# Counting the edge matrix inside the message pass of a two-layer graph network

## The chip, the cores and the metric

The kernel runs on one core of a Trainium2 chip. The metric is the device time of one execution in microseconds. Engines are called as in the profile: PE (TensorE matmuls), PEld (its weight loads), DVE (VectorE), ACT (ScalarE), POOL (GpSimd), SP (SyncE, which here only issues DMAs).

## The reference, cut to what matters

There are 12,500 nodes of 128 features and 412,500 edges, sorted by destination, with 32 attributes each.

```python
# layer 0: messages over the edges
h   = concat([x[row], edge_attr], -1) @ W1 + b1          # 160 -> 256
h   = gelu(layernorm(h, g1, be1))
msg = h @ W2 + b2                                         # 256 -> 128
agg = segment_sum(msg, col, num_segments=x.shape[0])
u   = gelu(layernorm(concat([x, agg], -1) @ Wu + bu, gu, beu)) + x
x   = layernorm(x + u)
# layer 1, twice: graph convolution with norm = dinv[src] * dinv[dst]
h   = relu(batchnorm(segment_sum((h @ W)[src] * norm, dst) + b))
```

The convolutions use the same edges twice. Where the destinations of a stretch of edges lie close together, the kernel multiplies with a dense matrix that holds how often each source occurs for each destination: the counts. Building these counts is what is moved here.

## The kernel before

**Tiling.** Edges come in groups of 1024 (8 tiles of 128), `G` = 404 groups. `RING` = 4: buffers are held for four groups, and the loops run over four groups a turn, 101 turns. A step for group `s` has `k = s % 4`; k = 0 and 2 are the even steps, k = 1 and 3 the odd ones.

**Message pass** (`message_pass`, from about 190 to 4275 us). SP loads for each group the indices, the edge attributes transposed (`ea_t`) and plain (`ea_n`). POOL gathers for each tile 128 rows of the node table with one indirect DMA (L510, `msg_rows`), eight a group. PE multiplies the attributes with `wm` (L526, `msg_ps_e`): four tiles' attributes lie in one 128-row tile, and `wm` has for each of the four a version that is zero outside its 32 rows. An f32 matmul has two records in the profile. Chunks of two tiles share a double buffer, so chunk c waits until DVE's join has taken chunk c - 2. DVE joins rows and product (L569, four times a group), computes the variance and an inverse root by Newton steps for two groups at once, makes the one-hot of destinations (L623), scales half of the tiles (L632) and shifts the other half (L642) after ACT has multiplied it (L736). ACT applies GELU (L745, four a group). PE sums by destination (L538, `msg_ps_sum`), chunks 0 and 1 of group s - 3 and chunks 2 and 3 of group s - 4 within step s. DVE adds the sum to a window of 64 nodes (L439), which ACT's queue loads from and stores to memory (L433, L426).

**Order in a step.** Each engine runs its own queue in order; semaphores tie them. PE: edge chunks 0, 1; segment sum of s - 4, chunks 2, 3; edge chunks 2, 3; segment sum of s - 3, chunks 0, 1. DVE: join 0, (even: root work; odd: a scale), join 1, the window add of s - 4, one-hot, join 2, join 3, variance, then in even steps the end of the root, four scales and two shifts. ACT: odd steps multiply, store of s - 4, load of s - 3, GELU of s - 2; even steps store, multiply, load, GELU. The store waits for DVE's add, the load for the store's landing.

**Codes** (`edge_codes`, to 4315 us): DVE computes for 2112 tiles the row of the source in its block (`row_of`) and a code of block and destination slot (`code`), one number for each edge.

**Counting** (`count_edges`, 4318 to 5628 us, 96 steps of 22 tiles). For each tile DVE compares a ramp with `row_of` (L872, 128x128) and with `code` (L874, 128x1089, f16 to bf16). PE multiplies the two marks, three matmuls of 363 columns, and adds up two tiles in PSUM (L888). ACT evicts the 1089 columns of each pair of tiles in one instruction (L899), and SP stores the counts of 11 pairs (L910). The convolutions read them later.

Of the kernel before, what the change touches and what calls it, by code (L numbers as in the profile page):

```python
# [23 lines left out]
F32 = mybir.dt.float32  # L24
# [43 lines left out]
FAR = -1.0e6  # L68

# [14 lines left out]
def ring_steps(engine, n, step):  # L84


    for k in range(RING):
        step(k, 0, k)
    with engine.Fori(1, n // RING) as i:
        for k in range(RING):  # L90
            step(i * RING + k, i, k)

# [20 lines left out]
class Shape:  # L113
    def __init__(self, n_nodes, n_groups):
# [11 lines left out]
        self.NCH = self.NT // CH_B  # L126

# [30 lines left out]
def prepare(nc, sh, a, m):  # L158

    with ExitStack() as ctx:  # L160
# [79 lines left out]
        def _(pool):  # L240
# [6 lines left out]
            nc.gpsimd.memset(m["wm"][:, :, :], 0.0).then_inc(made, 1)  # L247

        @block.vector
        def _(dve):  # L250
# [25 lines left out]
            dve.wait_ge(made, 3)  # L276
# [15 lines left out]
            for q in range(QK):  # L292
                r = slice(q * ED, (q + 1) * ED)
                link(nc.vector.tensor_tensor(m["wm"][r, q, 0:H], w1e[r, :], m["g1b"][r, :], ALU.mult))
# [3 lines left out]
            for q in range(QK):  # L298
                r = slice(q * ED, (q + 1) * ED)
                nc.vector.tensor_scalar(m["wm"][r, q, H:TV], prods[r, 2 * ED:3 * ED], 1.0 / H, None,  # L300
                                        ALU.mult).then_inc(folded, 1)
# [15 lines left out]
            link(nc.vector.tensor_tensor(m["place_first"][:, :, :], dst_cols[:, :, :],  # L317
# [3 lines left out]
        def _(pe):  # L321
            pe.wait_ge(centred, 3)
            pe.wait_ge(made, 3)
# [91 lines left out]
def window_add(nc, ctx, sh, m, name, acc, width, summed, first, ps_sum):  # L415


    held = ctx.enter_context(nc.sbuf_tensor(f"{name}_window", [WIN, width], F32))
    win_in, win_out, added = semaphores(nc, m, "win", ["in", "out", "added"])

    def store(act, s):
# [4 lines left out]
        act.dma_start(acc[bass.ds(low, WIN), :], held[:, :]).then_inc(win_out, 16)  # L426

    def load(act, s):
# [4 lines left out]
        act.dma_start(held[:, :], acc[bass.ds(low, WIN), :]).then_inc(win_in, 16)  # L433

    def add(dve, s, k):
# [3 lines left out]
        nc.vector.tensor_tensor(held[:, :], held[:, :], ps_sum[k % 2][0:WIN, 0:width], ALU.add).then_inc(added, 1)  # L439
# [7 lines left out]
def message_pass(nc, sh, a, m):  # L447

    with ExitStack() as ctx:
        def sb(name, shape, dt=F32):  # L450
# [18 lines left out]
        ps_sum = [ctx.enter_context(nc.psum_tensor(f"msg_ps_sum{k}", [P, 512], F32)) for k in range(2)]  # L469

        ps_const = ctx.enter_context(nc.psum_tensor("msg_ps_const", [P, 512], F32))
        iota, be1 = ps_const[:, H:H + WIN], ps_const[:, 0:H]
# [4 lines left out]
         ones_set, held) = own = semaphores(  # L477
            nc, m, "msg", ["ea_done", "joined", "stat", "var_ok", "newton", "multiplied", "scaled", "activated",
                           "placed", "summed", "ones_set", "held"])
        store, load, add, stored, added, win_sems = window_add(nc, ctx, sh, m, "msg", m["acc"], HC, summed, RING,  # L480
                                                               ps_sum)
        block = ctx.enter_context(nc.Block())

        @block.sync
        def _(sp):
            def step(s, i, k):
# [10 lines left out]
            ring_steps(sp, sh.G, step)  # L497
# [1385 lines left out]
```

## Time and profile before

| | us |
|---|---|
| median of three timed runs | 9602.35 (9599.67 to 9613.1) |
| profiled execution | 9592.34 |
| its span, first to last instruction | 9590.6 |
| busy in the span: PE | 8143.0 |
| DVE | 5702.8 |
| POOL | 5279.7 |
| ACT | 3012.0 |

The span holds, in this order: preparation and node table to about 185 us, the message pass, the codes, the counting, the node update, and the two convolutions. Busy shares over the whole span mix these; the stretch from 1000 to 4200 us is the steady message pass, 4320 to 5600 us the steady counting. The granted TensorE clock was 0.945 of full speed over the span. A matmul's end is modelled, so records of PE can overlap; DVE's, ACT's and POOL's follow each other nearly end to end.

### The profile page before, as it was taken

The page shows a single profiled execution, that of the slowest core. Times are in us where ns is not written, and L with a number is a line of the kernel's source. Part 1 is how long each engine was busy: PE and PEld are TensorE (multiplying, and loading weights), DVE is VectorE, ACT ScalarE, POOL GpSimd, SP SyncE. Part 2 cuts the span into 40 slices and gives each one's busy share as a digit, 9 for nine tenths or more (in the row PEclk, how much of TensorE's full clock was granted, in tenths as well). Part 3 has the DMA queues.
Part 4 walks back from the last instruction along what each step waited for, and adds up shares of the span by engine and source line. Part 5 has one row for each costly group of instructions (what it writes and reads, how often), then busy time and mean ns, then how long its engine had stood idle before and what let it go on. Part 6 is the DMA issues. An engine that isn't in the chain of part 4 may idle for free. (4 is left out here: it accounts for less than half of the span.)

```text
span 9590.6 us, 175483 instructions
## 1 busy us (share of the span) xinstructions
PE 8143.0 (85%) x42333; PEld 4404.2 (46%) x42333; DVE 5702.8 (59%) x16860; ACT 3012.0 (31%) x4832; POOL 5279.7 (55%) x5564
## 2 busy tenths in 40 slices
PE   5888888888888888868888876999999489999982
PEld 3544445554554545534444453444444244444441
DVE  5888888888888888879999975111111221111114
ACT  2333333333333333329999953000000010000002
POOL 1777777777777777750000003766666256666650
PEclk8999999999999999989999998999999799999995
DMA  6666666666666666654555555877777477877783
GB/s 200 171 171 171 171 171 171 171 171 171 171 171 171 171 171 171 171 134 212 222 226 228 222 215 181 259 251 254 253 248 249 103 251 249 256 249 248 248 223 101
DMA packets 1010088, 1922.26 MB, mean 200 GB/s; under 512 B 242342, under 2 KB 843679, under 8 KB 996512
## 3 DMA queue, kind: packets, MB, share of 16 engines
q1 hardware_dynamic: 620614, 1075.64, 32.6%
q0 software_dynamic: 266496, 757.95, 29.2%
q10 hardware_dynamic: 122560, 83.43, 2.8%
q8 instruction: 222, 3.64, 0.2%
q14 instruction: 196, 1.61, 0.0%
HBM read 1535.57 MB, written 380.84 MB: 200 GB/s over the span
## 5 line engine op out<-in xcount | busy, mean ns | idle before, releaser
L987 POOL DMA_INDIRECT conv_rows<-conv_table,conv_idx x2304 | 2204.0, 957 | 2797.2 <-DMA conv_idx<-in_src 1753.8
L510 POOL DMA_INDIRECT msg_rows<-table,msg_idx x3232 | 3056.2, 946 | 987.9 <-issue 883.5
L1022 PE MATMUL conv_ps_dense<-conv_adj,split 128*128 128x484 bf16 x14112 | 3021.4, 373 | 143.1 <-DMA conv_adj<-counts 75.0
L526 PE MATMUL msg_ps_e<-wm,msg_ea_t 128*128 128x288 f32 x6464 | 1986.5, 448 | 574.2 <-DVE msg_rows L569 557.0
L1022 PEld LDWEIGHTS conv_ps_dense<-conv_adj,split 128*128 128x128 bf16 x14112 | 1350.3, 97 | 1687.5 <-issue 143.1
L526 PEld LDWEIGHTS msg_ps_e<-wm,msg_ea_t 128*128 128x128 f32 x6464 | 1198.3, 200 | 1298.9 <-DVE msg_rows L569 880.6
L538 PE MATMUL msg_ps_sum<-msg_hid,msg_onehot 128*64 128x257 f32 x6464 | 1609.6, 392 | 11.5 <-ACT msg_hid L745 11.5
L569 DVE TENSOR_TENSOR msg_rows<-msg_rows,msg_ps_e 128x576 f32<-128x576 f32 x1616 | 1213.7, 751 | 638.3 <-DMA msg_rows<-table,msg_idx 529.0
L1045 DVE TENSOR_TENSOR cols<-cols,conv_ps_dense 128x11 f32 x2112 | 353.4, 167 | 1931.9 <-DVE cols L1045 1300.2
L888 PE MATMUL count_ps<-count_marks,count_rows 128*128 128x363 bf16 x6336 | 1143.7, 320 | 204.5 <-ACT count_held L899 151.8
L899 ACT ACTIVATE count_held<-count_ps 128x1089 bf16<-128x1089 f32 x1056 | 1184.7, 1178 | 168.4 <-PE count_ps L888 164.7
L745 ACT ACTIVATE msg_hid<-msg_hid 128x512 f32<-128x512 f32 x1616 | 884.3, 618 | 971.3 <-DVE msg_hid L642 971.3
L538 PEld LDWEIGHTS msg_ps_sum<-msg_hid,msg_onehot 128*64 128x64 f32 x6464 | 832.0, 139 | 758.1 <-issue 337.8
L736 ACT ACTIVATE msg_hid<-msg_rows,msg_rstd 128x256 f32<-128x256 f32 x1616 | 685.8, 495 | 1527.5 <-DVE msg_rstd L617 1516.9
L1623 ACT ACTIVATE cols<-cols,colc 128x896 f32<-128x896 f32 x28 | 29.2, 1041 | 3503.5 <-DVE cols L1630 3503.5
L874 DVE TENSOR_SCALAR count_marks<-ramp,code 128x1089 bf16<-128x1089 f16 x2112 | 1059.9, 502 | 0.1
L888 PEld LDWEIGHTS count_ps<-count_marks,count_rows 128*128 128x128 bf16 x6336 | 534.8, 98 | 813.4 <-DVE count_marks L874 557.4
L632 DVE SCALAR_TENSOR_TENSOR msg_hid<-msg_rows,msg_rstd,msg_ps_const 128x256 f32<-128x256 f32 x1616 | 717.5, 476 | 7.1
L872 DVE TENSOR_SCALAR count_rows<-ramp,row_of 128x128 bf16<-128x128 f16 x2112 | 526.9, 249 | 35.0 <-PEq L144 2.7
L642 DVE TENSOR_TENSOR msg_hid<-msg_hid,msg_ps_const 128x512 f32<-128x512 f32 x808 | 533.4, 681 | 1.6 <-ACT msg_hid L736 1.3
L1045 DVE TENSOR_TENSOR cols<-cols,conv_ps_near 128x64 f32 x288 | 63.9, 222 | 745.5 <-PE conv_ps_near L1009 487.5
L623 DVE TENSOR_TENSOR msg_onehot<-msg_ps_const,place 128x512 f32<-128x512 f32 x404 | 274.1, 678 | 0.0
(212 smaller groups left out, 3277.0 us busy)
## 6 DMA issues: line engine op xcount, KB each, us to landing
conv_adj<-counts SPq DMA_DIRECT2D x1344, 423.5 KB
counts<-count_held SPq DMA_DIRECT2D x96, 2964.5 KB, 8.6
msg_ea_t<-in_ea_t SPq DMA_DIRECT2D x404, 128.0 KB
msg_ea_n<-in_ea_n SPq DMA_DIRECT2D x404, 128.0 KB
msg_rows<-table,msg_idx POOLq DMA_INDIRECT x3232, 3.3
conv_rows<-conv_table,conv_idx POOLq DMA_INDIRECT x2304
msg_window<-acc ACTq DMA_DIRECT2D x404, 64.2 KB
acc<-msg_window ACTq DMA_DIRECT2D x404, 64.2 KB
```

What stands on the lines that cost most here:

```text
L510: nc.gpsimd.indirect_dma_start(rows[:, k, t, :], None, m["table"], bass.IndirectOffsetOnAxis(idx[:, k * TG + t:k * TG + t + 1], axis=0)).t ...
L526: last = nc.tensor.matmul(ps_e[:, c % 2, j, 0:TV], ea_t[:, k, t // QK, :], m["wm"][:, t % QK, :], start=True, stop=True)
L538: ins = nc.tensor.matmul(ps_sum[k % 2][0:WIN, 0:HC], onehot[:, k, t, :], hid[:, k, t, :], start=(t == 0), stop=(t == TG - 1))
L569: nc.vector.tensor_tensor(r, r, ps_e[:, c % 2, :, 0:TV], ALU.add).then_inc(joined, 1)
L632: ins = nc.vector.scalar_tensor_tensor(out=hid[:, k, t, 0:H], in0=rows[:, k, t, 0:H], scalar=rstd[:, k % 2, t:t + 1], in1=be1, op0=ALU.mul ...
L736: ins = nc.scalar.activation(hid[:, k, t, 0:H], rows[:, k, t, 0:H], ACT.Identity, scale=rstd[:, k % 2, t:t + 1])
L745: nc.scalar.activation(h, h, ACT.Gelu).then_inc(activated, 1)
L874: nc.vector.tensor_scalar(marks[:, k, :], m["ramp"][:, :], code[:, bass.ds(n, 1)], None, ALU.is_equal).then_inc(marked, 1)
L888: last = nc.tensor.matmul(ps[:, bank, c, 0:MW], rows[:, k, :], marks[:, k, c * MW:(c + 1) * MW], start=(t % 2 == 0), stop=(t % 2 == 1))
L899: nc.scalar.activation(held[:, h, :, j * SLOTS:(j + 1) * SLOTS].rearrange("p (c b) s -> p c b s", c=3), ps[:, (h * SUB + j) % 2, :, 0:MW]. ...
L987: nc.gpsimd.indirect_dma_start(rows[:, r, t, :], None, m["conv_table"][layer], bass.IndirectOffsetOnAxis(idx[:, r * TG + t:r * TG + t + 1] ...
L1022: last = nc.tensor.matmul(ps_dense[k][:, 0:dense], m["split"][:, c * CH_B + b, q * D:(q + 1) * D], adj[:, n % A_RING, :, :, b * SW:(b + 1) ...
```

## The change

`count_edges` goes away. `edge_codes` runs ahead of the message pass, and the message pass counts 22 tiles (11 pairs) in each turn of four groups. 101 turns make 2222 tiles; the last 110 have the code -1, which marks nothing. The pairs of a turn are spread over its four steps as 3, 3, 3 and 2 (`PAIRS_OF`). The third pair of a step is marked at the step's end and counted by PE and evicted by ACT in the next step.

- The row marks of a turn are made by two DVE instructions (12 and 10 tiles) from a ramp in PSUM, in place of 22.
- Code marks stay one DVE instruction a tile, in four buffers.
- PE counts a pair as three matmul pairs into two PSUM banks in turn (before: two sets of three banks), and ACT evicts each 363 columns by itself, 33 a turn (before: 11 of 1089).
- To make room in PSUM the two segment sums share one bank, on its lower and upper 64 partitions; the window buffer is split in the same way.
- `wm` is one [128, 288] matrix without zeros, and the edge matmul takes only the 32 rows of its tile.
- The loop over the message pass is unrolled to eight groups (`double_ring_steps`), since two count buffers take turns. The step's arguments `h` and `at` name the buffer and its row in memory.

```diff
+CT = 2 * SUB
+MARKS = 4
+PAIRS_OF = ((0, 1, 2), (3, 4, 5), (6, 7, 8), (9, 10))
+ROW_BATCH = {0: (0, 12), 2: (12, 22)}
...
+        self.CN = n_groups // RING
...
-    held = ctx.enter_context(nc.sbuf_tensor(f"{name}_window", [WIN, width], F32))
+    both = ctx.enter_context(nc.sbuf_tensor(f"{name}_window", [P, width], F32))
+    held = [both[h * WIN:(h + 1) * WIN, :] for h in range(2)]
...
-        ps_sum = [ctx.enter_context(nc.psum_tensor(f"msg_ps_sum{k}", [P, 512], F32)) for k in range(2)]
-
+        ps_both = ctx.enter_context(nc.psum_tensor("msg_ps_sum", [P, 512], F32))
+        ps_sum = [ps_both[h * WIN:(h + 1) * WIN, 0:HC] for h in range(2)]
...
+        ps_count = ctx.enter_context(nc.psum_tensor("msg_ps_count", [P, 2, 512], F32))
+        row_marks = sb("msg_row_marks", [P, CT, P], BF16)
+        code_marks = sb("msg_code_marks", [P, MARKS, MB * SLOTS], BF16)
+        counts = sb("msg_counts", [P, 2, MB, SW], BF16)
...
+            def keep_counts(done, h, at):
+
+                sp.wait_ge(evicted, done * (3 * SUB))
+                carry(sp, m["went"][2])
+                sp.dma_start(m["counts"][h][bass.ds(at, 1), :, :].rearrange("o p w -> p (o w)"),
+                             counts[:, h, 0:sh.NT, :].rearrange("p b w -> p (b w)")).then_inc(counts_out[h], 16)
...
+                if k == RING - 1 and not isinstance(s, int):
+                    keep_counts(i, 1 - h, at if h else at - 1)
...
-                        last = nc.tensor.matmul(ps_e[:, c % 2, j, 0:TV], ea_t[:, k, t // QK, :], m["wm"][:, t % QK, :],
+                        r = slice(t % QK * ED, (t % QK + 1) * ED)
+                        last = nc.tensor.matmul(ps_e[:, c % 2, j, 0:TV], ea_t[r, k, t // QK, :], m["wm"][r, :],
                                                 start=True, stop=True)
...
-            def step(s, i, k):
+            def count(i, h, p):
+
+                pe.wait_ge(marked, i * CT + (2 * p + 2))
+                for c in range(3):
+                    n = 3 * p + c
+                    if n == 0:
+                        wait_for(pe, evicted, i * (3 * SUB))
+                    elif n >= 2:
+                        pe.wait_ge(evicted, i * (3 * SUB) + (n - 1))
+                    for j in range(2):
+                        last = nc.tensor.matmul(ps_count[:, n % 2, 0:MW], row_marks[:, 2 * p + j, :],
+                                                code_marks[:, (2 * p + j + 2 * h) % MARKS, c * MW:(c + 1) * MW],
+                                                start=(j == 0), stop=(j == 1))
+                    last.then_inc(counted, 1)
+
+            def step(s, i, k, h, at):
                 edge_part(s, i, k, (0, 1))
+                if k >= 1:
+                    count(i, h, PAIRS_OF[k - 1][2])
                 if not isinstance(s, int):
                     segment_sum(s - 4, k, (2, 3))
                 edge_part(s, i, k, (2, 3))
+                count(i, h, PAIRS_OF[k][0])
                 if not isinstance(s, int) or s >= 3:
                     segment_sum(s - 3, (k - 3) % RING, (0, 1))
+                count(i, h, PAIRS_OF[k][1])
...
-            def even_step(s, i, k):
+            def mark_rows(i, k):
+
+                first, last = ROW_BATCH[k]
+                if not (isinstance(i, int) and i == 0):
+                    dve.wait_ge(counted, i * (3 * SUB) - (3 * SUB - last // 2 * 3))
+                n = last - first
+                nc.vector.tensor_tensor(row_marks[:, first:last, :], ramp_row[:, None, :].broadcast_to([P, n, P]),
+                                        m["row_of"][:, bass.ds(i * CT + first, n)][:, :, None].broadcast_to([P, n, P]),
+                                        ALU.is_equal)
+
+            def mark_codes(i, h, p):
+
+                wait_for(dve, counted, i * (3 * SUB) + 3 * (p - 1))
+                for j in range(2):
+                    t = 2 * p + j
+                    nc.vector.tensor_scalar(code_marks[:, (t + 2 * h) % MARKS, :], m["ramp"][:, :],
+                                            m["code"][:, bass.ds(i * CT + t, 1)], None, ALU.is_equal).then_inc(
+                                                marked, 1)
+
+            def even_step(s, i, k, h):
                 pair = i * 2 + k // 2 - 1
                 join(s, i, k, 0)
                 root_shift(pair)
+                mark_rows(i, k)
+                mark_codes(i, h, PAIRS_OF[k][0])
                 join(s, i, k, 1)
                 root_guess(pair)
                 if not isinstance(s, int):
...
                 place(s - 2, (k - 2) % RING)
                 root_times(pair, 0)
+                mark_codes(i, h, PAIRS_OF[k][1])
                 join(s, i, k, 2)
...
                     shift(s - 2, (k - 2) % RING, c)
-
-            def odd_step(s, i, k):
+                if len(PAIRS_OF[k]) > 2:
+                    mark_codes(i, h, PAIRS_OF[k][2])
+
+            def odd_step(s, i, k, h):
...
                 join(s, i, k, 0)
                 scale(s - 2, kl, pair, 0)
+                mark_codes(i, h, PAIRS_OF[k][0])
                 join(s, i, k, 1)
...
                 scale(s - 2, kl, pair, 2)
+                mark_codes(i, h, PAIRS_OF[k][1])
                 join(s, i, k, 2)
...
-            def step(s, i, k):
+            def evict(i, h, p, at):
+
+                if p == 0:
+                    act.wait_ge(counts_out[h], at * 16 + 16)
+                for c in range(3):
+                    n = 3 * p + c
+                    act.wait_ge(counted, i * (3 * SUB) + (n + 1))
+                    nc.scalar.activation(
+                        counts[:, h, c * BANK_B:(c + 1) * BANK_B, p * SLOTS:(p + 1) * SLOTS],
+                        ps_count[:, n % 2, 0:MW].rearrange("p (b s) -> p b s", s=SLOTS), ACT.Copy).then_inc(evicted, 1)
+
+            def step(s, i, k, h, at):
                 pair = i * 2 + k // 2 - 1
+                if k >= 1:
+                    evict(i, h, PAIRS_OF[k - 1][2], at)
                 if k % 2 and (not isinstance(s, int) or s >= 2):
                     multiply(s - 2, (k - 2) % RING, pair)
                 if not isinstance(s, int):
-                    store(act, s - 4)
+                    store(act, s - 4, k)
+                for p in PAIRS_OF[k][0:2]:
+                    evict(i, h, p, at)
                 if k % 2 == 0 and (not isinstance(s, int) or s >= 2):
                     multiply(s - 2, (k - 2) % RING, pair)
                 if not isinstance(s, int) or s >= 3:
-                    load(act, s - 3)
+                    load(act, s - 3, k + 1)
                 if not isinstance(s, int) or s >= 2:
                     gelu(s - 2, (k - 2) % RING)
...
-def count_edges(nc, sh, m):
...
+            edge_codes(nc, sh, a, m)
             rounds_of(nc, sh, m, lambda: message_pass(nc, sh, a, m))
...
-            edge_codes(nc, sh, a, m)
-            count_edges(nc, sh, m)
```

## Rows read from the trace of the kernel before

**Rows 1.** Windows, core 0: stretch, us, busy us (instructions) by engine, PEclk, DMA share, GB/s

```profile
1000.00:4200.00 3200.00, 2765.62 (x10234) 1604.94 (x10233) 2629.58 (x7040) 1214.94 (x2560) 2420.37 (x2561) 0.96 0.62 171
4320.00:5600.00 1280.00, 1127.27 (x6249) 527.15 (x6247) 1247.93 (x4167) 1167.65 (x1041) 0.00 (x0) 1.00 0.52 223
```

**Rows 2.** Lines, 1000 to 4200 us: busy us, mean ns of one, idle before, releasers

```profile
L510 POOL DMA_INDIRECT msg_rows<-table,msg_idx x2561 | 2421.5, 946 | 779.9 <-issue 700.2 <-DVE msg_hid L642 62.4 <-DVE msg_hid L632 17.4
...
L569 DVE TENSOR_TENSOR msg_rows<-msg_rows,msg_ps_e 128x576 f32<-128x576 f32 x1280 | 961.3, 751 | 490.1 <-DMA msg_rows<-table,msg_idx 404.0 <-PE msg_ps_e L526 53.8 <-issue 28.4
```

**Rows 3.** Timeline, ends of codes and counting: start us, us, engine line, [idle before]

```profile
4314.17 1.26 DVE L842 TENSOR_SCALAR code<-code 128x2112 f32<-128x2112 f32 x1
...
5628.29 0.40 SPq L1260 DMA_DIRECT2D upd_sums<-acc  x1
```

**Rows 4.** Timeline, counting stage, 4331 to 4334 us

```profile
4331.62 0.51 DVE L874 TENSOR_SCALAR count_marks<-ramp,code 128x1089 bf16<-128x1089 f16 x1
...
4332.03 0.25 DVE L872 TENSOR_SCALAR count_rows<-ramp,row_of 128x128 bf16<-128x128 f16 x1
...
4333.16 2.18 PE L888 MATMUL count_ps<-count_marks,count_rows 128*128 128x363 bf16 x12 [0.21 <-ACT count_held L899]
```

**Rows 5.** Timeline, the codes: a tensor_tensor with one operand broadcast

```profile
4298.66 3.55 DVE L830 TENSOR_TENSOR codes_place<-codes_dst,codes_low_b 128x3264 f32<-128x3264 int32 x1
```

**Rows 6.** Timeline, message pass, 2001 to 2022 us: an even and an odd step

```profile
2001.47 0.76 DVE L569 TENSOR_TENSOR msg_rows<-msg_rows,msg_ps_e 128x576 f32<-128x576 f32 x1 [0.47 <-issue]
...
2001.76 1.95 PE L538 MATMUL msg_ps_sum<-msg_hid,msg_onehot 128*64 128x257 f32 x8
...
2002.76 0.76 DVE L569 TENSOR_TENSOR msg_rows<-msg_rows,msg_ps_e 128x576 f32<-128x576 f32 x1 [0.37 <-DMA msg_rows<-table,msg_idx]
...
2003.65 2.21 PE L526 MATMUL msg_ps_e<-wm,msg_ea_t 128*128 128x288 f32 x8
2003.86 0.42 DVE L439 TENSOR_TENSOR msg_window<-msg_window,msg_ps_sum 64x257 f32<-64x257 f32 x1 [0.26 <-PE msg_ps_sum L538]
...
2005.14 0.51 ACTq L426 DMA_DIRECT2D acc<-msg_window  x1
2005.68 0.76 DVE L569 TENSOR_TENSOR msg_rows<-msg_rows,msg_ps_e 128x576 f32<-128x576 f32 x1 [0.63 <-DMA msg_rows<-table,msg_idx]
...
2008.13 0.76 DVE L569 TENSOR_TENSOR msg_rows<-msg_rows,msg_ps_e 128x576 f32<-128x576 f32 x1 [1.61 <-DMA msg_rows<-table,msg_idx]
...
2012.57 2.19 ACT L745 ACTIVATE msg_hid<-msg_hid 128x512 f32<-128x512 f32 x4
...
2013.63 0.75 DVE L569 TENSOR_TENSOR msg_rows<-msg_rows,msg_ps_e 128x576 f32<-128x576 f32 x1
...
2014.66 1.69 ACT L736 ACTIVATE msg_hid<-msg_rows,msg_rstd 128x256 f32<-128x256 f32 x4
...
2015.74 0.41 DVE L439 TENSOR_TENSOR msg_window<-msg_window,msg_ps_sum 64x257 f32<-64x257 f32 x1
...
2020.15 0.51 ACTq L433 DMA_DIRECT2D msg_window<-acc  x1
...
2021.46 0.76 DVE L569 TENSOR_TENSOR msg_rows<-msg_rows,msg_ps_e 128x576 f32<-128x576 f32 x1
```

**Rows 7.** Evictions on ACT: timeline at 5635 us, then lines of 4320 to 5600 us

```profile
5635.55 1.02 ACT L1345 ACTIVATE upd_cols<-upd_ps_t 128x1024 f32<-128x1024 f32 x1 [16.97 <-PE upd_ps_t L1313]
...
5636.83 0.81 ACT L1345 ACTIVATE upd_cols<-upd_ps_t 128x768 f32<-128x768 f32 x1 [0.26 <-PE upd_ps_t L1313]
...
L899 ACT ACTIVATE count_held<-count_ps 128x1089 bf16<-128x1089 f32 x1041 | 1168.0, 1178 | 166.9 <-PE count_ps L888 163.2
```

**Rows 8.** Page, DMA issues: KB each, median us from issue to landing

```profile
counts<-count_held SPq DMA_DIRECT2D x96, 2964.5 KB, 8.6
```

**Rows 9.** By source line, 1000 to 4200 us: duration ns min/median/max, first and last start

```profile
L587 DVE TENSOR_SCALAR msg_var<-msg_dot x320: 158/172/422, 1000.9 to 4190.5; 128x8 f32<-128x8 f32 x160
...
L510 POOL DMA_INDIRECT msg_rows<-table,msg_idx x2561: 942/946/1154, 999.7 to 4199.9; - x197
```

## What the change does to the time: the prediction

> **What bounds the kernel now.** I read the page first, its forty slices above all: a long message pass, then a stage in which DVE is at nine tenths or more, POOL at zero and ACT high, then the two convolutions. The second stage is the counting that the change moves. The busy time by windows gives its price to the reader: between 1000 and 4200 us POOL is busy 2420 us, DVE 2630, PE 2766, ACT 1215; between 4320 and 5600 us DVE is busy 1248 of 1280 and POOL not at all [rows 1]. 3200 us hold 2561 gathers [rows 2], eight to a group, so 320 groups: 10.0 us a group, 40.0 us for the four groups of one turn of the ring, and 404 groups are 101 turns.
>
> The costliest lines of the message pass name its bound. A gather is 946 ns busy, with 700 us of "issue" between 2561 of them: 1.25 us each, back to back, 32 x 1.25 = 40.0 us a turn. POOL's issue of gathers sets the pace; the join (L569) waits 404 us for gathered rows and only 54 us for PE [rows 2]. So per turn DVE is busy 2629.6/80 = 32.9 us and idle 7.1, of which 5.05 are waits for gathers. ACT is busy 15.2 us a turn, PE 34.6.
>
> **What is removed.** The last instruction of the codes ends at 4314.17 + 1.26 = 4315.4 us, the next stage issues its first load at 5628.29 [rows 3]. Between lie the whole counting stage and its barriers: 1312.9 us. The copy of the first places goes too (under 2 us) and two memsets come; I take 1314 in all. The codes themselves (some 37 us) are moved ahead of the message pass and cost what they did: nothing ran beside them before and nothing will. Their four loads on SP's queue move with them and stand alone there as before.
>
> **What is added to a turn.** 22 marks of 128x1089, 2 row-mark instructions, 66 matmuls, 33 evictions, and one store of counts; 101 turns of 22 tiles, 2222 where 2112 were counted.
>
> DVE: in the counting stage a mark starts 0.41 us ahead of the next instruction (4331.62 to 4332.03) [rows 4]: 22 x 0.41 = 9.0 us. The row marks, 128x1536 and 128x1280, don't exist before; the nearest row is a broadcast tensor_tensor of 3264 elements in 3.55 us [rows 5], 1.09 ns an element: 1.67 + 1.39 = 3.1 us, in place of 22 small ones. DVE: 32.9 + 9.0 + 3.1 = 45.0 us of work, 47.1 with today's other idle time, over POOL's 40.0. So POOL stops being the bound and the 5 us of gather waits go; DVE and what it waits for are late next.
>
> PE: twelve counting matmuls take 2.18 us, 0.18 each [rows 4]: 11.9 us a turn. Edge matmuls: eight records (four matmuls) 2.21 us, segment sum: eight records 1.95 us [rows 6]; eight of each in a turn, 33.3. The edge matmuls now contract over 32 rows, and neighbours lie on different row strips, so they may run side by side. No row shows such a pair. Bounds: nothing gained, or (four strips at once) three quarters of 17.7 us gained; a cost in switching would be of the order of one matmul, 0.18, at each change. I take half, a pair at a time, as the two matmuls ahead of each wait are on two strips. PE's own sum is then 36 us, or 45 without a gain: under DVE's either way, before waits. The Trainium skill ("TensorEngine Tiling (Array Packing)", Key Properties) says that a change of tiling mode drains TensorE; no row shows such a change, and by it the switches would cost something where I have put nothing.
>
> ACT: the eviction of 363 columns isn't there before. PSUM evictions of 1024 and 768 columns take 1.02 and 0.81 us, so 0.82 ns a column and 0.48 us for 363; by the strided one of counting (1178 ns for 1089) it is 0.58 [rows 7]. I take 0.48, from two sizes. 33 x 0.48 = 15.8, ACT 31 us of work a turn.
>
> DMA: a store of 2964.5 KB landed in 8.6 us [rows 8]; engines are busy 0.62 of 40 us now [rows 1], 24.8 + 8.6 = 33.4 us of a longer turn. SP issues it behind the loads of group k = 3, for the block before, whose evictions are long done: nothing waits behind it. The separate halves of the window buffer change no wait.
>
> **The new circuit.** The work fits; the order of waits doesn't quite. PE may have two count banks in flight, so the third matmul pair of each count waits for an ACT eviction, and behind it on PE wait the segment sum and the next edge matmuls. On ACT the evictions stand in line with store, multiply and GELU, and behind an eviction that waits for PE stand these. DVE's marks wait for counts two pairs back, which I find done. I follow ACT and PE from one window add on DVE to the next, with terms from the timeline [rows 6] and a hop between engines of 0.13 (join ends 2003.52, PE starts 2003.65): add 0.42; until the store is off ACT's queue 1.37 (add's end 2004.28, issue's end 2005.65); evict 0.48; PE's third pair 0.13 + 0.36 = 0.49; segment sum 1.95; the next pair's three matmul pairs and evictions 2.0 (0.36, then three evictions and hops); in an even step multiply 1.69, in an odd step the load's 0.51; GELU 2.19; evict the pair left over 0.48; PE third 0.49; segment sum 1.95; hop 0.15, and the next add can run. That is 13.7 us from an even step's add and 12.5 from an odd one's.
>
> DVE alone takes, from add to add [rows 6]: even to odd, 2003.86 to 2015.74 less the gather waits 0.63 and 1.61 is 9.6, with three pairs of marks (0.82 each) 12.1. Odd to even, 5.7 to the next join, then 2.4 less the waits 0.37 and 0.26, with three pairs of marks and a row mark: 11.6. From k = 3 to k = 0 there is one pair less and no count left over ahead of the segment sum, so ACT doesn't come in: 10.8 on DVE. DVE alone: 12.1 + 11.6 + 12.1 + 10.8 = 46.6, near the 47.1 above. With the slower of the two on each link: 13.7 + 12.5 + 13.7 + 10.8 = 50.7 us a turn. The edge matmuls of the second half are hidden in this: 1.1 us (half of 2.21) beside the store's 1.9.
>
> Sum: 9592.3 (this execution; its span is 9590.6, and the median of the three timed runs, 9602, is 0.1% above it) - 1314 + 101 x (50.7 - 40.0) = 9592 - 1314 + 1081 = 9359. I predict 9360.
>
> **Rivals.**
> (a) DVE alone sets the pace, 46.6 to 48 us, because evictions fall into gaps of ACT that my circuit doesn't see. For it: ACT has only 31 us of work and the two sums for DVE agree. Against: the orders on both queues are fixed and in each link the ACT path is the longer by 0.9 to 1.6. 9592 - 1314 + 101 x 6.6 = 8945, to 9086 at 48.
> (b) The row strips bring nothing (the change doesn't do what it says of them). The second-half edge matmuls then take 2.21 + 0.36 + 0.13 = 2.7 us after the segment sum where the store path takes 1.9: +0.8 on three links, 53.0 us, 9592 - 1314 + 1313 = 9591, no change. Nothing in the trace speaks against it but that the strips are free of each other.
> (c) Slower: DVE's marks and POOL's descriptor writing exclude each other. The marks (2.7 elements a ns, [rows 4]) run faster than one element a cycle and have never run beside gathers. If a gather keeps them out for all of its 0.946, which is 0.76 of POOL's time now, a mark waits 0.76 x 0.47 = 0.36 us on average, 22 x 0.36 = 7.9, DVE 46.6 + 7.9 = 54.5 us: 9592 - 1314 + 1465 = 9743. It decides against the change from 53 us on, that is from 0.29 us a mark. Against it: small tensor_scalars beside the gathers have a median of 172 ns and only the worst is 422 [rows 9], so something keeps them out now and then, up to 0.25 us, seldom. The Trainium skill ("SBUF — State Buffer", Who interferes with whom) states this rule: a tensor_scalar in a 2-port mode and a GpSimd operation take a shared port pair in turn, each for its whole instruction. Read with the full gather as that operation it gives this rival; the medians agree only with a short hold.
> (d) The other side of it: each mark keeps POOL out for its 0.41 us. 40.0 + 22 x 0.41 = 49.0 us, POOL again the bound, 9592 - 1314 + 909 = 9187. A gather reaches 1154 ns at worst now [rows 9], beside operations far smaller.
>
> **How the numbers follow.** My forecast, the circuit at 49 to 52 us (9187 to 9490), has 0.52. (a) 0.19, (b) 0.10, (c) 0.07, (d) 0.06, and 0.06 for a turn that is longer by something else, half of them over the 53 us that undo the gain. About 0.2% is what a measurement of this kernel tells from no change. (b) splits around it: 0.03 faster, 0.04 same, 0.03 slower. Faster: 0.52 + 0.19 + 0.06 + 0.03 + 0.03 = 0.83; same 0.05; slower 0.07 + 0.03 + 0.02 = 0.12. The range goes from (a)'s lower end, 8950, to (b), 9590; outside stay (c), a quarter of (a) and pieces of (b) and the rest, under 0.2.
>
> **What the profile will show.** Right: turns near 50.7 us; gather waits of the join near nothing; waits of L439 for PE of about 1 us in three of four groups; PE's counting matmuls waiting for ACT's evictions; POOL idle behind DVE's scale. (a) would show DVE busy over 95% of the pass; (b) edge matmuls at 2.2 us for eight records still; (c) marks well over 502 ns; (d) gathers over 946 ns and no idle between. I am wrong above all if an eviction or the store's queue time differs: each 0.1 us in one step of the circuit, three links a turn, is 30 us.

## The result, and the profile after

| | us |
|---|---|
| median of four timed runs | 10454.81 (10442.99 to 10463.49) |
| the kernel before, beside it | 9605.85 (9599.67 to 9613.1) |
| ratio | 1.088, 95% interval 1.087 to 1.090 |
| profiled execution | 10459.64, span 10457.9 |

The change makes the kernel 8.8% slower, where 9360 us were forecast. It does what it says: the counting stage is gone. The distance between one window add on DVE (L453) and the fourth after it is a turn: 61.5 us on average from 1000 to 4000 us, against 50.7 forecast and 40.0 before. 10459.6 - 101 x 61.5 leaves 4248 us for all else, where the prediction had 9592 - 1314 - 4040 = 4238. So nearly the whole miss of 1100 us lies in the turn: 101 x 10.8 = 1091.

The windows view of the kernel after, for the stretch of [rows 1] and then in slices of 10 us (columns as there):

```profile
1000.00:4200.00 3200.00, 2290.77 (x10091) 965.60 (x10092) 2386.02 (x5827) 1573.81 (x3381) 1644.77 (x1664) 0.81 0.52 161
...
3000.00:3010.00 10.00, 5.78 (x32) 2.51 (x30) 6.05 (x13) 3.59 (x7) 7.09 (x8) 1.00 0.65 214
3010.00:3020.00 10.00, 8.15 (x32) 3.35 (x32) 7.67 (x26) 2.74 (x7) 1.70 (x3) 0.66 0.78 290
3020.00:3030.00 10.00, 6.25 (x30) 2.63 (x26) 6.79 (x14) 6.67 (x16) 6.74 (x7) 0.83 0.48 137
3030.00:3040.00 10.00, 6.25 (x31) 2.59 (x32) 9.79 (x21) 6.11 (x13) 5.86 (x6) 0.89 0.45 117
3040.00:3050.00 10.00, 9.24 (x44) 4.08 (x42) 6.46 (x23) 2.79 (x7) 1.89 (x2) 0.77 0.24 63
```

No engine is full: DVE, the busiest, is at 75%. What stands out against [rows 1] is the granted TensorE clock, 0.81 of full speed where it was 0.96.

The lines view of the kernel after, 1000 to 4200 us, with the rows that answer to [rows 2] and [rows 9] and the new ones (busy us, mean ns of one, idle before and its releasers):

```profile
L545 POOL DMA_INDIRECT msg_rows<-table,msg_idx x1664 | 1644.8, 988 | 1554.3 <-DVE msg_hid L687 1094.7 <-issue 447.1 <-DVE msg_hid L697 12.5
L574 PE MATMUL msg_ps_sum<-msg_hid,msg_onehot 128*64 128x257 f32 x3331 | 1110.8, 492 | 0.0
L589 PE MATMUL msg_ps_count<-msg_code_marks,msg_row_marks 128*128 128x363 bf16 x3432 | 867.1, 369 | 747.2 <-ACT msg_counts L843 391.7 <-DVE msg_code_marks L718 355.5
L843 ACT ACTIVATE msg_counts<-msg_ps_count 128x363 bf16<-128x363 f32 x1717 | 808.2, 503 | 1497.3 <-PE msg_ps_count L589 1417.9 <-issue 67.9
L624 DVE TENSOR_TENSOR msg_rows<-msg_rows,msg_ps_e 128x576 f32<-128x576 f32 x834 | 620.1, 743 | 102.2 <-issue 91.6 <-PE msg_ps_e L562 10.6
L718 DVE TENSOR_SCALAR msg_code_marks<-ramp,code 128x1089 bf16<-128x1089 f16 x1144 | 541.0, 516 | 1.9
```

Evictions and counting matmuls now wait for each other, as the circuit of the prediction has it. POOL idles behind DVE's scale. The join no longer waits for gathers, only 92 us for "issue" (idle time for which the profile shows no cause) and 11 for PE.

The waits view of DVE in the same stretch (us in total, times, longest):

```profile
DVE msg_window L453 <- PE msg_ps_sum L574: 450.3, 156, 4.4
DVE msg_hid L697 <- ACT msg_hid L823: 208.6, 104, 4.2
DVE msg_rows L624 <- issue: 91.6, 26, 3.8
```

The add waits for PE's segment sum in three of four groups (156 of 208), as foreseen, but for 2.9 us each, not 1. The timeline of the kernel after shows one such link, from the add of k = 0 to that of k = 1, and a stretch ahead of it:

```profile
3002.79 0.77 PE L562 MATMUL msg_ps_e<-wm,msg_ea_t 32*128 32x288 f32 x8
3003.49 1.95 PE L574 MATMUL msg_ps_sum<-msg_hid,msg_onehot 128*64 128x257 f32 x8
...
3010.91 0.41 DVE L453 TENSOR_TENSOR msg_window<-msg_window,msg_ps_sum 64x257 f32<-64x257 f32 x1
3010.98 1.33 PE L562 MATMUL msg_ps_e<-wm,msg_ea_t 32*128 32x288 f32 x4 [2.56 <-DVE msg_rows L624]
...
3014.93 3.08 PE L574 MATMUL msg_ps_sum<-msg_hid,msg_onehot 128*64 128x257 f32 x8
...
3017.94 0.79 PE L589 MATMUL msg_ps_count<-msg_code_marks,msg_row_marks 128*128 128x363 bf16 x4
...
3020.85 1.48 DVE L697 TENSOR_TENSOR msg_hid<-msg_hid,msg_ps_const 128x512 f32<-128x512 f32 x2 [3.00 <-ACT msg_hid L823]
...
3023.29 0.79 PE L589 MATMUL msg_ps_count<-msg_code_marks,msg_row_marks 128*128 128x363 bf16 x4 [3.09 <-DVE msg_code_marks L718]
...
3025.09 3.12 PE L574 MATMUL msg_ps_sum<-msg_hid,msg_onehot 128*64 128x257 f32 x8
...
3028.35 0.43 DVE L453 TENSOR_TENSOR msg_window<-msg_window,msg_ps_sum 64x257 f32<-64x257 f32 x1 [2.23 <-PE msg_ps_sum L574]
```

Eight records of the same segment sum take 1.95 us at 3003.49, as in [rows 6], and 3.08 and 3.12 us at 3014.93 and 3025.09, where PE had waited 2 to 3 us shortly before. Over the whole stretch eight records take 1110.8 / 3331 x 8 = 2.67 us on average. Both slow sums lie in the circuit, so PE's slowness comes back to it as a longer wait. This link is 17.4 us long where 13.7 were forecast.

### The profile page after: what moved, and what is told of

The parts are those of the page before. It is cut to its first block and busy times, and to the rows that moved or that the text cites. A ratio compares the mean times of both kernels' runs of the same rounds, so it can differ in the third digit from the quotient of the medians.

```text
span 10457.9 us, 177773 instructions
## 1 busy us (share of the span) xinstructions
PE 7944.7 (76%) x42663; PEld 3715.0 (36%) x42663; DVE 5747.2 (55%) x15055; ACT 3349.9 (32%) x7109; POOL 5413.1 (52%) x5563
## 5 line engine op out<-in xcount | busy, mean ns | idle before, releaser
L589 PE MATMUL msg_ps_count<-msg_code_marks,msg_row_marks 128*128 128x363 bf16 x6666 | 1683.1, 369 | 1463.2 <-ACT msg_counts L843 764.8
L843 ACT ACTIVATE msg_counts<-msg_ps_count 128x363 bf16<-128x363 f32 x3333 | 1569.1, 503 | 2898.8 <-PE msg_ps_count L589 2731.3
L574 PE MATMUL msg_ps_sum<-msg_hid,msg_onehot 128*64 128x257 f32 x6464 | 2154.9, 492 | 17.7 <-ACT msg_hid L832 17.7
L589 PEld LDWEIGHTS msg_ps_count<-msg_code_marks,msg_row_marks 128*128 128x128 bf16 x6666 | 508.9, 104 | 2634.0 <-ACT msg_counts L843 1351.8
L574 PEld LDWEIGHTS msg_ps_sum<-msg_hid,msg_onehot 128*64 128x64 f32 x6464 | 1050.6, 175 | 1021.9 <-issue 803.1
L718 DVE TENSOR_SCALAR msg_code_marks<-ramp,code 128x1089 bf16<-128x1089 f16 x2222 | 1050.9, 516 | 7.7 <-PE msg_ps_count L589 4.3
L562 PE MATMUL msg_ps_e<-wm,msg_ea_t 32*128 32x288 f32 x6464 | 770.7, 493 | 360.1 <-DVE msg_rows L624 306.8
L453 DVE TENSOR_TENSOR msg_window<-msg_window,msg_ps_sum 64x257 f32<-64x257 f32 x404 | 169.5, 420 | 895.5 <-PE msg_ps_sum L574 867.0
L562 PEld LDWEIGHTS msg_ps_e<-wm,msg_ea_t 32*128 32x128 f32 x6464 | 315.9, 205 | 758.5 <-DVE msg_rows L624 370.3
L709 DVE TENSOR_TENSOR msg_row_marks<-msg_ps_const,row_of 128x1536 bf16<-128x1536 f32 x202 | 326.8, 1618 | 0.0
## 6 DMA issues: line engine op xcount, KB each, us to landing
counts<-msg_counts SPq DMA_DIRECT2D x101, 2964.5 KB, 13.2
```

The lines of the kernel that those rows point to most:

```text
L562: last = nc.tensor.matmul(ps_e[:, c % 2, j, 0:TV], ea_t[r, k, t // QK, :], m["wm"][r, :], start=True, stop=True)
L574: ins = nc.tensor.matmul(ps_sum[k % 2], onehot[:, k, t, :], hid[:, k, t, :], start=(t == 0), stop=(t == TG - 1))
L589: last = nc.tensor.matmul(ps_count[:, n % 2, 0:MW], row_marks[:, 2 * p + j, :], code_marks[:, (2 * p + j + 2 * h) % MARKS, c * MW:(c + 1) ...
L718: nc.vector.tensor_scalar(code_marks[:, (t + 2 * h) % MARKS, :], m["ramp"][:, :], m["code"][:, bass.ds(i * CT + t, 1)], None, ALU.is_equal ...
L843: nc.scalar.activation(counts[:, h, c * BANK_B:(c + 1) * BANK_B, p * SLOTS:(p + 1) * SLOTS], ps_count[:, n % 2, 0:MW].rearrange("p (b s) - ...
```

## The experiments

The theory after this reading: the waits of the new circuit, together with the cheaper edge matmuls, leave TensorE idle so often that its clock falls to the lower of its two levels (1.2 GHz, full is 2.4) for stretches, and the matmuls that lie in the circuit grow with it. The rivals: the circuit is long for its evictions alone, whatever the clock; or the loop head, or the order of the left-over pair, is to blame. "After" is the profiled 10459.64 us in all comparisons. Each version but the last was executed once; the kernel before, executed beside them, took 9574 to 9622 us, so differences under 50 us say little.

**Edge matmul over all 128 rows again** (each edge then gets the sum of four tiles' products, so values differ).

```diff
-  last = nc.tensor.matmul(ps_e[:, c % 2, j, 0:TV], ea_t[r, k, t // QK, :], m["wm"][r, :],
+  last = nc.tensor.matmul(ps_e[:, c % 2, j, 0:TV], ea_t[:, k, t // QK, :], m["wm"][:, :],
```

> The changed kernel with the edge matmuls over all 128 rows again (each edge then gets the sum of four tiles' attribute products, so its values differ). Theory (the evictions' circuit idles PE, and the clock granted to an idling PE lengthens it): eight edge records go from 0.77 back to 2.2 us, PE idles less, the granted clock of the message pass rises from 0.81 to about 0.9 and the segment sums get shorter; the turn moves from 61.5 us by less than 2 us either way, 10250 to 10650. Rival (PE's plain work sets the turn, whatever its clock): 1.4 us more in each of three links, 65.8 us a turn, 10880.

10226.08 us, a turn of 59.0, a little under the theory's range. More matmul work, 234 us less time, and the clock of the pass is back at 0.95:

```profile
1000.00:4200.00 3200.00, 2556.35 (x10540) 1389.39 (x10537) 2492.88 (x6087) 1630.66 (x3526) 1715.04 (x1737) 0.95 0.55 169
```

So row tiling, which does shorten eight edge records from 2.21 to 0.77 us, costs time in this kernel.

**No evictions** (the counts are not taken out of PSUM, zeros are stored).

```diff
-  elif n >= 2:
-      pe.wait_ge(evicted, i * (3 * SUB) + (n - 1))
...
-  for p in PAIRS_OF[k][0:2]:
-      evict(i, h, p, at)
```

> The changed kernel without ACT's 33 evictions a turn and without PE's waits for them; zeros are stored as counts. Theory (the evictions tie PE to ACT's queue): PE never waits in a count, DVE's own 46 us and 1.9 us of loop heads are left, 48 to 50 us a turn, about 9100 to 9300. Rival (what lengthened the turn is DVE's marks and PE's half clock, not the evictions): still over 56 us, over 9900.

9457.99 us, a turn of 51.4. The evictions and PE's waits for them carry 10 us a turn. But the clock is only 0.87 and the add still waits 164 us for PE: the evictions are not the whole of it, and the time stays 160 us over the range of the theory.

**The kernel before, its message pass unrolled to eight groups** (its `ring_steps` replaced by `double_ring_steps`).

> The kernel before, with the message pass unrolled to eight groups on SP, PE, DVE and ACT and nothing else changed. If the 3.7 us idle at each loop head of the changed kernel comes from unrolling alone, DVE shows it here 50 times; POOL's pace may hide part: 9605 to 9790. If it comes only with the longer program of the changed kernel: 9605 and no such idle.

9634.39 us beside 9621.57 before, no clear difference. The loop head shows on DVE (40 waits) but hides behind POOL's pace:

```profile
DVE msg_rows L581 <- issue: 138.5, 40, 4.0
```

**The left-over pair counted after the segment sum and the second edge chunks, and evicted after the store.**

```diff
                 edge_part(s, i, k, (0, 1))
-                if k >= 1:
-                    count(i, h, PAIRS_OF[k - 1][2])
...
                 edge_part(s, i, k, (2, 3))
+                if k >= 1:
+                    count(i, h, PAIRS_OF[k - 1][2])
...
-                if k >= 1:
-                    evict(i, h, PAIRS_OF[k - 1][2], at)
...
                     store(act, s - 4, k)
+                if k >= 1:
+                    evict(i, h, PAIRS_OF[k - 1][2], at)
```

> The changed kernel; PE counts the pair left over from the step before after the segment sum and the edge matmuls, and ACT evicts it after the store. Theory (on each link the add waits behind ACT's GELU, an eviction and PE's third matmul): the add no longer waits for it, three links lose 1 to 3 us each, 54 to 58 us a turn, 9700 to 10100. Rival (the same work only moves to the next wait): within 1% of 10455.

10763.71 us: worse, against both expectations. The wait for PE is gone from the add, but two new ones take its place: for counts, which free the marks' four buffers, and for the window's load. Why the load comes late was not followed. The clock falls further, to 0.79:

```profile
DVE msg_code_marks L718 <- PE msg_ps_count L589: 280.2, 150, 2.1
DVE msg_window L453 <- DMA msg_window<-acc: 243.7, 46, 6.8
```

**Unrolled to sixteen groups**, 25 loop turns instead of 50.

> The changed kernel with the message pass unrolled to sixteen groups on SP, PE, DVE and ACT (25 turns of the loop, not 50). If each jump back to the loop's head costs DVE its 3.7 us: 25 x 3.7 = 93 us less, 10360. If the cost goes with the amount of program fetched, not with the jump: 10455.

10434.87 us, 25 less, where 93 were expected if the jump costs, and none if not. The join's wait for "issue" leaves the list, but waits of the join for PE's edge matmuls come (80.4 us, longest 5.3). Half the heads are nearly no gain here.

**A filler.** Three more edge matmuls over all rows, into a bank that the second edge chunk then overwrites; they do nothing for the result.

```diff
+  if c == 1:
+      for _ in range(3):
+          nc.tensor.matmul(ps_e[:, 1, 0, 0:TV], ea_t[:, k, 0, :], m["wm"][:, :], start=True, stop=True)
```

> The changed kernel; ahead of edge chunk 1 PE does three more edge matmuls over all 128 rows, whose result the chunk's own matmul overwrites (about 1.7 us of work a group at a place where PE waits 3 us, nothing else changed). Theory (the waits lower PE's clock and that lengthens the circuit): the granted clock of the pass rises from 0.81 to over 0.9, segment sums fall from 0.49 to about 0.42 a record, 10000 to 10250, under the run with full rows because the second-half edge matmuls stay short. Rival (clock without effect, PE's work counts): 10455 or more.

9937.78 us: 522 us less by adding work to TensorE, more than the theory asked. Windows, then two rows of the lines view, of the kernel with the filler:

```profile
1000.00:4200.00 3200.00, 2616.97 (x12502) 1225.77 (x12501) 2625.87 (x6421) 1724.37 (x3730) 1814.88 (x1835) 0.96 0.57 177
```

```profile
L577 PE MATMUL msg_ps_sum<-msg_hid,msg_onehot 128*64 128x257 f32 x3670 | 971.6, 410 | 0.0
L592 PE MATMUL msg_ps_count<-msg_code_marks,msg_row_marks 128*128 128x363 bf16 x3786 | 831.7, 330 | 529.2 <-ACT msg_counts L846 438.2 <-DVE msg_code_marks L721 91.0
```

The clock is 0.96, the segment sum 410 ns a record (492 after, 391 before), a counting matmul 330 (369 after). The turn is 55.9 us, with links of 16.5, 13.0, 13.6 and 12.7 us. Eight records of the segment sum take 971.6 / 3670 x 8 = 2.12 us on average, not 2.67; the six that lie in the circuit of a turn give 3.3 of the 5.6 us gained.

The clock is not all that counts. The version with full rows has nearly the same clock (0.934 over the span, here 0.937) and is 288 us slower, with its edge matmuls at full length.

**One filler instead of three.**

> The changed kernel with one filler matmul a step instead of three. Theory (the granted clock falls because TensorE has too little to do, so each filler buys back some clock): the clock lies between the 0.855 of the change and the 0.937 with three fillers, about 0.88, and the time between 10455 and 9938, about 10250. Rival (the fillers work by something other than the clock, such as a later start of the second edge chunk): the time hardly follows the clock, and one filler gives under 60 us or all of the 520.

10253.88 us at a clock of 0.895 over the span. With no, one and three fillers the clocks and times are 0.855, 0.895, 0.937 and 10460, 10254, 9938 us: with more fillers the clock rises and the time falls, step by step. A later start of the second edge chunk, the rival of this run, would not need the clock, and could not shorten a segment sum.

**The counts stored in four parts.** In the filler's timeline the longest link, k = 0 to k = 1, begins with the counts store:

```profile
3030.02 0.36 SPq L511 DMA_DIRECT2D counts<-msg_counts  x1
...
3033.43 0.42 DVE L453 TENSOR_TENSOR msg_window<-msg_window,msg_ps_sum 64x257 f32<-64x257 f32 x1 [0.50 <-DMA msg_window<-acc]
3035.27 0.51 ACTq L440 DMA_DIRECT2D acc<-msg_window  x1
3035.96 0.89 ACT L846 ACTIVATE msg_counts<-msg_ps_count 128x363 bf16<-128x363 f32 x2 [4.17 <-issue]
3036.94 3.43 PE L577 MATMUL msg_ps_sum<-msg_hid,msg_onehot 128*64 128x257 f32 x8
```

Its windows there:

```profile
3030.00:3035.00 5.00, 4.37 (x26) 1.94 (x24) 4.50 (x11) 1.80 (x4) 3.81 (x4) 1.00 1.08 391
3035.00:3040.00 5.00, 3.47 (x10) 1.64 (x10) 4.78 (x18) 1.40 (x3) 1.50 (x2) 0.72 0.97 361
```

The DMA engines are full for 10 us (share 1.08 and 0.97), the add waits for the window's load, the store of the window is issued 1.4 us after the add's end where it was 0.9 in [rows 6], and the segment sum behind all this runs at the lower clock.

```diff
-  if k == RING - 1 and not isinstance(s, int):
-      keep_counts(i, 1 - h, at if h else at - 1)
+  if k == RING - 1 and not (isinstance(i, int) and i < 1):
+      keep_counts(i, 1 - h, at if h else at - 1, 0)
+  elif k < RING - 1 and not (isinstance(i, int) and i < 2):
+      keep_counts(i - 1, h, at - 1, k + 1)
```

> The changed kernel with the three filler matmuls, and the counts of four groups stored in four DMAs, one a step, instead of one. Theory (with the clock back, what is left of the gap is the burst of the counts store, which with the window loads fills the DMA engines from the window 3030 to 3040 us on and makes the link k0 to k1 16.5 us long against a forecast 13.7): the link falls to about 14, the turn from 55.9 to 53.5 to 55, and the time from 9938 to 9700 to 9850 us. Rival (the burst lies beside the work, and the long link comes from something else): within 40 us of 9938, with the link still at 16 or more.

9754.13 us, 184 less; a turn of 54.3. The adds in its timeline, one turn from a loop head on and one link more, with a join and an eviction that wait for PE, and its windows over two segment sums:

```profile
1054.84 0.41 DVE L453 TENSOR_TENSOR msg_window<-msg_window,msg_ps_sum 64x257 f32<-64x257 f32 x1
...
1071.02 0.43 DVE L453 TENSOR_TENSOR msg_window<-msg_window,msg_ps_sum 64x257 f32<-64x257 f32 x1 [0.75 <-PE msg_ps_sum L594]
...
1083.98 0.42 DVE L453 TENSOR_TENSOR msg_window<-msg_window,msg_ps_sum 64x257 f32<-64x257 f32 x1 [1.79 <-PE msg_ps_sum L594]
...
1097.61 0.43 DVE L453 TENSOR_TENSOR msg_window<-msg_window,msg_ps_sum 64x257 f32<-64x257 f32 x1 [0.62 <-PE msg_ps_sum L594]
...
1104.59 0.76 DVE L644 TENSOR_TENSOR msg_rows<-msg_rows,msg_ps_e 128x576 f32<-128x576 f32 x1 [0.56 <-PE msg_ps_e L582]
...
1109.37 0.41 DVE L453 TENSOR_TENSOR msg_window<-msg_window,msg_ps_sum 64x257 f32<-64x257 f32 x1 [0.62 <-DMA msg_window<-acc]
...
1120.04 0.89 ACT L863 ACTIVATE msg_counts<-msg_ps_count 128x363 bf16<-128x363 f32 x2 [0.16 <-PE msg_ps_count L609]
...
1123.11 0.43 DVE L453 TENSOR_TENSOR msg_window<-msg_window,msg_ps_sum 64x257 f32<-64x257 f32 x1 [0.62 <-PE msg_ps_sum L594]
```

```profile
1058.00:1062.00 4.00, 4.00 (x10) 1.81 (x10) 3.77 (x15) 0.50 (x1) 0.00 (x0) 0.50 0.09 19
...
1112.00:1116.00 4.00, 3.71 (x20) 1.74 (x18) 3.78 (x17) 1.83 (x5) 0.79 (x1) 1.00 0.39 91
```

In the half turn without a loop head the links average 13.9 (here 13.7), 13.0, 13.6 and 11.7 us: 52.2, beside the forecast's 13.7, 12.5, 13.7 and 10.8. In the half with one, the link into k = 0 is 13.7 and the next 16.0 (here 16.2), 4.1 us more in eight groups. The clock is 0.50 in that link, and its segment sum takes 3.69 us against 1.95: about 1.7 of the 4.1 are the clock again.

**Three count banks, one eviction of 1089 columns a pair**, as in the counting stage before; the bank comes from DVE's constants, which move from PSUM to SBUF.

```diff
-  iota, ramp_row, be1 = ps_const[:, H:H + WIN], ps_const[:, H:H + P], ps_const[:, 0:H]
-  ps_count = ctx.enter_context(nc.psum_tensor("msg_ps_count", [P, 2, 512], F32))
+  ramp_row = sb("msg_ramp_row", [P, P])
+  iota, be1 = m["iota"], m["be1b"]
+  ps_count = ctx.enter_context(nc.psum_tensor("msg_ps_count", [P, 3, 512], F32))
...
-  for c in range(3):
-      n = 3 * p + c
-      act.wait_ge(counted, i * (3 * SUB) + (n + 1))
+  act.wait_ge(counted, i * SUB + (p + 1))
```

> The changed kernel with DVE's constants in SBUF, three count banks, and one eviction of 1089 columns a pair as in the kernel before: PE never waits within a pair, ACT has 11 evictions of 1.18 us a turn, not 33 of 0.50. Theory (PE's third matmul pair behind ACT is in the circuit, half a us and two hops each time): 55 to 58 us a turn, 9800 to 10100. Rival (the same wait moves to the next pair, or SBUF constants slow DVE): over 10300.

9750.53 us, a little under the range, with a clock of 0.86 in the pass and a turn of 54.6. The hops between PE and ACT inside a pair are gone, and this gives more than the fillers do, at a clock only a little higher than after's 0.81. The price is on POOL:

```profile
L545 POOL DMA_INDIRECT msg_rows<-table,msg_idx x1875 | 2136.5, 1139 | 1063.9 <-issue 481.9 <-DVE msg_hid L682 389.9 <-DVE msg_hid L692 192.1
```

A gather takes 1139 ns on average (988 after). The timelines of this run and of the kernel after, each with a gather beside the row mark of ten tiles, show where:

```profile
2011.80 2.46 POOL L545 DMA_INDIRECT msg_rows<-table,msg_idx  x1 [0.30 <-issue]
2011.82 1.49 DVE L704 TENSOR_TENSOR msg_row_marks<-msg_ramp_row,row_of 128x1280 bf16<-128x1280 f32 x1
```

```profile
2052.56 0.94 POOL L545 DMA_INDIRECT msg_rows<-table,msg_idx  x1 [0.30 <-issue]
2052.58 1.49 DVE L709 TENSOR_TENSOR msg_row_marks<-msg_ps_const,row_of 128x1280 bf16<-128x1280 f32 x1
```

From 1000 to 3000 us the gathers beside a row mark take 1.93 us on average with the ramp in SBUF (101 of them) and 0.97 with the ramp in PSUM (138); those with no DVE instruction beside them take 0.95 in both kernels. So the constants' move lengthens the gathers, not the new evictions.

**With the filler as well.**

> Both of the last two: three banks with one eviction a pair, and the three extra edge matmuls. If they act on different links their gains add: 52 to 56 us a turn, 9500 to 9850. If both remove the same wait: no better than the better of the two by over 50 us.

9466.89 us beside 9589.79 before, again a little under the range. The two gains, 709 and 522 us alone, don't quite add up: together they are 993.

**And the counts stored in four parts.**

> The version with three count banks, one eviction a pair and the filler, and the counts store in four parts as well. Theory: the split store takes the wait for the window's DMA (55.0 us of 3200 in the run without it) away and shortens the link after the store: 9250 to 9400 us against 9467. Rival (burst harmless): 9430 to 9500.

9336.11 us beside 9574.48, within the range. The same version, in four executions:

> The version with three count banks, the three filler matmuls and the counts store in four parts, once more and against the kernel before in three rounds, for an interval: 9310 to 9370 us, a ratio of 0.970 to 0.978 to the kernel before. If its 9336 us had been a chance of one execution, the ratio would lie within 0.99 to 1.00, as in the version with the store in one piece (9467 us).

9352.35 us (9347.62 to 9364.58) against 9606.28: ratio 0.974, interval 0.972 to 0.975. This version is 2.6% faster than the kernel before. Its windows and DVE's waits:

```profile
1000.00:4200.00 3200.00, 2852.57 (x13834) 1447.04 (x13835) 2888.13 (x7114) 1766.87 (x2730) 2341.25 (x2031) 0.96 0.66 197
```

```profile
DVE msg_rows L639 <- issue: 106.9, 32, 3.6
DVE msg_window L453 <- PE msg_ps_sum L594: 73.9, 126, 2.0
DVE msg_hid L712 <- ACT msg_hid L838: 73.6, 32, 3.0
```

DVE is 90% busy, the turn is 50.3 us, and the largest wait left is the loop head's. Whether another engine's queue for the window's store and load would help was not tried.

## Why the prediction was wrong

**The bound and the removal held.** POOL's issue of gathers ceased to be the bound, and what lies outside the turns came to 4248 us for 4238.

**The work of DVE and ACT held, PE's did not.** DVE 2386.02 / 3200 x 61.5 = 45.9 us a turn (forecast 45.0), ACT 30.2 (31), an eviction 503 ns (0.48). A mark takes 541.0 / 1144 = 0.47 us of DVE (0.41); 22 of them are 1.4 us more, so the other work came out 0.5 us less than taken. PE is busy 2290.77 / 3200 x 61.5 = 44.0 us, where 36 were forecast, although the row strips gave more than was taken: eight edge records 0.77 us, not 1.1. The Trainium skill ("TensorEngine Tiling (Array Packing)", Key Properties) says that a change of tiling mode drains TensorE. The trace shows no price against the forecast: at 3002.79 four edge matmuls and the change to the segment sum after them take 0.70 us together, where 1.1 were put for the matmuls alone; what the change costs within the 0.70 no run parts.

**The step that failed** is "I follow ACT and PE from one window add on DVE to the next, with terms from the timeline". Its terms for PE (1.95 for a segment sum, 0.36 for a matmul pair) are those of a clock of 0.96 [rows 1], of a kernel whose PE was 86% busy, while the change made PE wait inside every link and took two thirds of its edge work away. The granted clock went to 0.81, and the segment sum, which lies in the circuit twice in each of three links, to 2.67 us on average and 3.1 in the link shown: 6 x (2.67 - 1.95) = 4.3 us a turn in these sums alone. With the clock back (three fillers) the turn falls from 61.5 to 55.9. Of the miss of 10.8 us a turn that is 5.6, and the clock's share is likely larger: the fillers take time too (the join at 1104.59 waits 0.56 us), and the longest link of the filler's kernel still has a segment sum of 3.43 us.

The Trainium skill has this ("TensorE: Matmul & The Clock Gate", A second HAM failure mode: psum-queue depth-cycling): a TensorE that idles briefly again and again while it cycles through PSUM banks swings between its two clock levels. The trace agrees, with slices from 0.66 to 1.00. It should have stood among the rivals as a mechanism of this circuit; the one named rival that was slower than the kernel before was (c), of ports, and the range ended at 9590.

**The rest of the miss.** "DMA: 24.8 + 8.6 = 33.4 us of a longer turn" added shares over a turn, though a store of 2964.5 KB is a burst. It landed in 13.2 us, not 8.6, and window loads, which are in the circuit, were under way in it: 1.6 us a turn, by the run with four parts. The unrolled loop's head isn't in the prediction at all: 4.1 us in two turns, 2.05 a turn, with the fillers and the store in four parts, some 0.85 of it by the clock again. This size comes from comparing the two half turns of one trace; no run takes the head away, and with the clock low, halving the heads gained 25 us in all, while other waits took their place. What is left is 54.3 - 2.05 - 50.7 = 1.5 us, 0.9 of it in the link into k = 0: in the one shown DVE waits 0.56 us for the edge matmuls behind the fillers and 0.62 for the window's load. So the circuit itself was nearly right: where clock, burst and head are out of the way its links add up to 52.2 us for 50.7, 3% more, the worst of them (11.7 for 10.8) 8%. One wait was missing from it, that of PE's counts for DVE's marks: 355.5 us in the kernel after, 6.8 a turn, but at full clock it delays the eviction at 1120.04, which the link's last sum waits for, by 0.16 us only.

**The rivals.** (a) DVE alone: refuted, DVE is 75% busy. (b) Row strips bring nothing: refuted, and their gain harms. (c) Marks kept out by gathers: mean 516 ns, beside the 502 that the prediction names; not the cause. (d) Gathers kept out by marks: 988 ns mean for 946, some 1.3 us a turn of a POOL that has time; not the cause. The direction was wrong because the forecast stood only 2.3 us under the 53 that undo the gain. The low clock (5.6 us) would have passed that alone, and so would the rest (5.2): with three fillers, at a clock of 0.96 in the pass, the kernel still takes 9938 us. None of the four rivals contained either term.

## What to carry to other kernels

When a change puts TensorE into a circuit of waits, or makes its work cheaper, don't take its durations from a profile at full clock: write the sum at both clock levels, and give the lower one a chance of its own. Read the clock by slices before and after; if it fell and the matmuls lie on the path, cheap useless matmuls in the gaps, or the less clever form of a useful one, may be the faster kernel. Shortening the circuit itself (one eviction a pair in place of three) was worth more here than the clock, 709 us against 522. Then look for bursts: the store of 3 MB cost by when it started, not by its share of the turn.

## What the runs showed of the hardware

- More matmul work made the kernel faster, three times over: full-row edges -234 us, one filler -206, three fillers -522, with clocks over the span of 0.934, 0.895 and 0.937 for 0.855.
- The same eight segment-sum records took 1.95 us at a granted clock of 1.00 and 3.69 at 0.50.
- Gathers went from 988 to 1139 ns on average when three constants of DVE moved from PSUM to SBUF, and the one beside the row mark of ten tiles from 0.94 to 2.46 us. The Trainium skill has a rule for it ("SBUF — State Buffer", Who interferes with whom): a DVE instruction with two inputs in SBUF contends with a GpSimd instruction that reads SBUF, through a shared read interface. The trace agrees for the row marks, but not for every such instruction: the product `msg_prod` of two SBUF tiles ran beside 201 gathers of the kernel before (1000 to 3000 us), and they took 0.95 us on average, like those with no DVE instruction beside them.
- Once in a loop turn DVE's first instruction comes up to 3.8 us late (26 times in 3200 us). Unrolled to sixteen groups, the instruction queue moved 633 packets instead of 513, the wait left DVE's list, and waits for PE took its place.
